# Sliding-window attention stack inside an eight-core megakernel: the residual stream held straight with a shifted copy made by GpSimd, and TensorE, ScalarE and VectorE work reordered around it

**Profiler page.** The page is one execution under the profiler, slowest core; times in us unless marked ns, Lnnn a source line. Parts: engine busy times, 40 slices in busy tenths (PEclk is TensorE's granted clock), DMA queues, the critical chain, the costliest instruction groups (busy, mean ns, idle before and its releaser), DMA issues. The chain is left out here.

```text
span 902.9 us, 18892 instructions; the slowest of 8 cores (892.8 to 902.9 us)
## 1 busy us (share of the span) xinstructions
PE 739.4 (82%) x7234; PEld 526.9 (58%) x7234; DVE 549.6 (61%) x1122; ACT 478.1 (53%) x832; POOL 268.1 (30%) x400
## 2 busy tenths in 40 slices
PE   3979975845999989998976948999899998849678
PEld 3866864633566656665655625666566566538447
DVE  5336322224788887887854446777778888635344
ACT  0533332223777777777752436777777767523432
POOL 5010001313444444444402044444444444200300
PEclk7989996967999999999996979999999999869989
DMA  6336001000225243352115301252525331112100
GB/s 165 99 80 193 2 1 42 2 1 11 64 57 165 56 152 96 111 158 51 42 48 161 113 0 43 51 169 61 163 61 164 88 119 43 48 53 88 52 1 7
DMA packets 34489, 69.56 MB, mean 77 GB/s; under 512 B 8152, under 2 KB 11488, under 8 KB 34400
## 3 DMA queue, kind: packets, MB, share of 16 engines
q1 hardware_dynamic: 34400, 68.35, 25.8%
HBM read 44.61 MB, written 0.13 MB: 50 GB/s over the span
## 5 line engine op out<-in xcount | busy, mean ns | idle before, releaser
L2630 POOL TENSOR_TENSOR stage_cos_k<-stage_raw_k,stack_tables 128x1024 f32<-128x1024 f32 x24 | 56.8, 2365 | 228.5 <-ACT stage_raw_k L2499 228.5
L2535 ACT ACTIVATE stack_kT<-stage_turn 64x512 f32<-64x512 f32 x96 | 56.5, 588 | 27.1 <-PE stage_turn L2349 25.9
L2390 PE MATMUL stage_context_psum<-stack_v_win,stage_probsT 128*32 128x128 f32 x1536 | 53.4, 281 | 20.7 <-ACT stage_probsT L2545 19.3
L2390 PEld LDWEIGHTS stage_context_psum<-stack_v_win,stage_probsT 128*32 128x32 f32 x1536 | 40.2, 111 | 43.9 <-ACT stage_probsT L2545 40.9
L2637 POOL TENSOR_TENSOR stage_sum_k<-stage_cos_k,stage_sin_k 128x1024 f32<-128x1024 f32 x24 | 56.8, 2365 | 1.9
L533 PE MATMUL stage_h_psum<-stage_xT,experts_w_up 128*128 128x256 f32 x192 | 54.1, 408 | 1.9 <-DMA experts_w_down<-in_L_w_down 1.4
L2313 PE MATMUL stage_kv_psum<-stack_wk,stage_z 128*128 128x512 f32 x96 | 51.1, 657 | 3.8 <-PEq L2213 3.8
L2545 ACT ACTIVATE stage_probsT<-stage_team_psum 128x512 f32<-128x512 f32 x48 | 28.3, 589 | 45.7 <-PE stage_team_psum L2376 45.7
L2367 PE MATMUL stage_team_psum<-stack_kT,stage_qT 128*32 128x128 f32 (+1 forms) x1536 | 51.9, 269 | 0.0
L2367 PEld LDWEIGHTS stage_team_psum<-stack_kT,stage_qT 128*32 128x32 f32 x1536 | 39.0, 109 | 22.0 <-issue 22.0
L2408 PE MATMUL stage_team_psum<-stage_ctxT,stack_wo 128*128 128x128 f32 x384 | 48.5, 279 | 0.0
(11 more groups left out here) (360 smaller groups left out, 1753.3 us busy)
## 6 DMA issues: line engine op xcount, KB each, us to landing
stack_v_win<-stage_v SPq DMA_DIRECT2D x144, 128.0 KB, 2.4
stack_wq<-in_T_wq SPq DMA_DIRECT2D x12, 512.0 KB, 6.6
stack_wk<-in_T_wk SPq DMA_DIRECT2D x12, 512.0 KB, 5.0
stack_wv<-in_T_wv SPq DMA_DIRECT2D x12, 512.0 KB, 7.9
stack_wo<-in_T_wo SPq DMA_DIRECT2D x12, 512.0 KB, 8.6
stack_v_win<-stage_v SPq DMA_DIRECT2D x72, 64.0 KB, 2.0
stack_w<-in_T_w SPq DMA_DIRECT2D x12, 341.0 KB, 7.1
stack_w<-in_T_w SPq DMA_DIRECT2D x12, 192.0 KB, 6.9
```

The costliest lines, as they stand in the source:

```text
L2390: ins = nc.tensor.matmul(tiles4(context_psum[:, :])[block_of(b), j, :], probsT[:, m, j, block_of(b)], v_win[:, half_of(step), b, :, GROUPE ...
L2535: nc.scalar.activation(kT[lane, pairs_of(m), h, here(step)], tiles4(turn[:, :])[lane], ACT.Copy).then_inc(att["kT"], 1)
L2630: nc.gpsimd.tensor_tensor(by_head(cos_k[:, :]), by_head(raw_k[:, :]), cos, ALU.mult).then_inc(att["turned_k"], 1)
```

**Starting point.**

- median of 3 runs: 907.84 us (905.34 to 927.16)
- profiled execution: 904.76 us, slowest core's span 902.9 us (cores 892.8 to 902.9)
- granted TensorE clock, mean of each core: 0.928 to 0.939
- busy, share of the span: TensorE 82%, VectorE 61%, ScalarE 53%, GpSimd 30%
- first to last rotation of k in the stack's steps (GpSimd, 24 times): 209.1 to 762.0 us
- one steady step (334.04 to 355.22 us): 21.18 us: TensorE 19.39, VectorE 16.98, ScalarE 15.43, GpSimd 9.24 us busy; granted clock 1.00
- one steady step of the other half (355.22 to 376.40 us): 21.18 us: TensorE 19.38 us busy; granted clock 1.00

**Computes.**

```python
def shift_tokens(t):                       # second half of the features comes from the token before
    a, s = jnp.split(t, 2, -1)
    s = jnp.pad(s, ((0, 0), (1, 0), (0, 0)))[:, :-1]
    return jnp.concatenate([a, s], -1)

def attn_layer(x, Wqkv, qs, ksc, Wo):      # 16 heads of 64, window 32
    q, k, v = split heads of x @ Wqkv      # 128 -> 3 x 1024
    q, k = l2norm(q) * qs, l2norm(k) * ksc, then rotated with scales
    out = local_attention(q, k, v)         # each block of 32 queries sees its own 32 keys and the 32 before
    return out @ Wo                        # 1024 -> 128

def ffn_layer(x, g, bln, W1, b1, W2, b2):
    xn = layernorm(x) * g + bln
    a, gate = jnp.split(xn @ W1 + b1, 2, -1)          # 128 -> 2 x 341
    return a * gelu(gate) @ W2 + b2
...
    for layer in range(6):
        x = shift_tokens(x)
        x = x + attn_layer(x, ...)
        x = x + ffn_layer(x, ...)
```

**Change tried.** The residual is kept straight in a new tile zs, and the shifted tile z, which the projections read, becomes a copy made by GpSimd in two instructions (shift_on). Both residual additions become one VectorE instruction each. The transpose ahead of the layer norm becomes two matmuls with the identity, which apply the shift. The straightening at the end of the stack goes. On TensorE both teams' scores stand in a row at the head of the body, and the q projection is split into two halves, each behind one transpose of probabilities. On ScalarE the raw copy of k is made in halves, the copies of kT and v change places (v is now copied after qT, ahead of the table load for exp; in the very first body it is copied early). GpSimd scales k in halves and takes the layer norm's power ahead of the refinement of q. VectorE takes both shifts first and multiplies q by cos in halves.

```diff
-        z = sb("z", [P, SEQ + 1])
+        z, zs = sb("z", [P, SEQ + 1]), sb("zs", [P, SEQ])
...
-            def project_q(step):
-
-                pe.wait_ge(*att("qT", step))
-                project(step, q_psum, "q")
+                project(step, kv_psum, "k", 0)
+                project(step, kv_psum, "k", 1)
+            def project_q(step, c):
+                if c == 0:
+                    pe.wait_ge(*att("qT", step))
+                project(step, q_psum, "q", c)
...
-                nc.tensor.transpose(fxs_psum, zc[:, layer_of(step) % 2, here(step)], chip.ident[:, :]).then_inc(att["fxs_psum"], 1)
+                pe.wait_ge(*att("zc", step, 1))
+                own, shifted_by_one = zc[:, layer_of(step) % 2, later(step)], zc[:, layer_of(step) % 2, here(step)]
+                nc.tensor.matmul(fxs_psum[:, low], own, chip.ident[:, low], start=True, stop=True)
+                nc.tensor.matmul(fxs_psum[:, high], shifted_by_one, chip.ident[:, high], start=True, stop=True).then_inc(att["fxs_psum"], 1)
...
             def body(s):
 
                 e, u = s, s + 1
+                if runs(e):
+                    score(e, 0)
+                    score(e, 1)
                 if runs(u):
                     project_k(u)
                 if runs(e):
-                    score(e, 1)
                     turn_probs(e, 0)
                 if runs(u):
-                    project_q(u)
+                    project_q(u, 0)
                 if runs(e):
                     weigh(e, 0)
                     turn_probs(e, 1)
+                if runs(u):
+                    project_q(u, 1)
+                if runs(u) and not runs(e):
+                    project_v(u)
+                if runs(e):
                     weigh(e, 1)
                     turn_context(e, 0)
                     turn_context(e, 1)
...
                     to_tokens(e)
                 if runs(u):
                     turn_k(u, 0)
+                if runs(u) and runs(e):
                     project_v(u)
                 if runs(e):
                     turn_normed(e)
...
                     turn_q(u, 1)
                 if runs(e):
                     down(e)
-                if runs(u):
-                    score(u, 0)
...
-            def copy_raw(step):
-
-                act.wait_ge(*att("proj", step, NTH["k"] + 1))
-                if step:
+            def copy_raw(step, c):
+                act.wait_ge(*att("proj", step, c + 1))
+                if step and c == 0:
                     act.wait_ge(*att("turned_k", step, 1 - 2))
-                nc.scalar.activation(raw_k[:, :], flat(kv_psum), ACT.Copy).then_inc(att["raw_k"], 1)
+                nc.scalar.activation(raw_k[:, c * 512:(c + 1) * 512], kv_psum[:, c, :], ACT.Copy).then_inc(att["raw_k"], 1)
...
             def body(s):
 
                 e, u = s, s + 1
                 if runs(e):
                     exponential(e, 0)
                 if runs(u):
-                    copy_raw(u)
-                    squares(u, "k", raw_k[:, :], square_k)
+                    copy_raw(u, 0)
+                    copy_raw(u, 1)
                 if runs(e):
                     copy_probsT(e, 0)
                     exponential(e, 1)
+                if runs(u):
+                    squares(u, "k", raw_k[:, :], square_k)
+                if runs(e):
                     copy_probsT(e, 1)
                 if runs(u):
-                    first_root(u, "k")
                     squares(u, "q", flat(q_psum), square_q)
+                if runs(u) and not runs(e):
+                    copy_v(u)
                 if runs(e):
                     copy_ctxT(e, 0)
+                if runs(u):
+                    first_root(u, "k")
+                if runs(e):
                     copy_ctxT(e, 1)
                 if runs(u):
                     first_root(u, "q")
...
                 if runs(e):
                     normed(e)
                 if runs(u):
-                    copy_v(u)
+                    copy_kT(u, 1)
                 if runs(e):
                     gate(e)
                 if runs(u):
                     copy_qT(u, 0)
-                    copy_kT(u, 1)
                     copy_qT(u, 1)
-                if runs(e) and runs(u):
+                if runs(u) and runs(e):
+                    copy_v(u)
                     ready_exp()
 
             for s in range(-1, STEPS):
                 body(s)
-            straighten()
...
+            def scale_k(step, m):
+                if m == 0:
+                    pool.wait_ge(*att("rnorm", step, NTH["k"] + 1))
+                    pool.wait_ge(*att("turned_k", step, 2))
+                    pool.wait_ge(*att("kT_psum", step))
+                columns, heads = slice(m * 512, (m + 1) * 512), slice(m * 2 * GROUPED, (m + 1) * 2 * GROUPED)
+                by = rnorm["k"][:, heads].rearrange("p (h o) -> p h o", o=1).to_broadcast([P, 2 * GROUPED, LD])
+                nc.gpsimd.tensor_tensor(by_head(rows_k[:, columns]), by_head(sum_k[:, columns]), by, ALU.mult).then_inc(att["rows_k"], 1)
...
+            def shift_on(step):
+                pool.wait_ge(*att("zs", step, 1))
+                if half_of(step) == 0:
+                    pool.wait_ge(*att("proj", step + 1, PROJECTED["v"]))
+                nc.gpsimd.tensor_copy(z[low, here(step)], zs[low, here(step)]).then_inc(att["z"], 1)
+                nc.gpsimd.tensor_copy(z[high, later(step)], zs[high, here(step)]).then_inc(att["z"], 1)
+                pool.wait_ge(*att("z", step, 6))
             def body(s):
 
                 e, u = s, s + 1
                 if runs(u):
                     cos_of_k(u)
+                    sum_of_k(u)
                     clamp(u, "k")
-                    sum_of_k(u)
                     refine(u, "k")
                     clamp(u, "q")
-                    scale_k(u)
+                    scale_k(u, 0)
+                    scale_k(u, 1)
+                if runs(e):
+                    deviation(e)
+                if runs(u):
                     refine(u, "q")
                 if runs(e):
-                    deviation(e)
+                    shift_on(e)
 
             for s in range(-1, STEPS):
                 body(s)
...
-                to = zc[:, layer_of(step) % 2, :]
                 dve.wait_ge(*att("out_psum", step, 1))
-                dve.wait_ge(*att("z", step, 2))
-                nc.vector.tensor_tensor(to[low, here(step)], out_psum[low], z[low, here(step)], ALU.add).then_inc(att["zc"], 1)
-                nc.vector.tensor_tensor(to[high, later(step)], out_psum[high], z[high, later(step)], ALU.add).then_inc(att["zc"], 1)
+                if step >= HALVES:
+                    dve.wait_ge(*att("zs", step - 1))
+                nc.vector.tensor_tensor(zc[:, layer_of(step) % 2, later(step)], out_psum, zs[:, here(step)], ALU.add).then_inc(att["zc"], 1)
...
-                zs = zc[:, layer_of(step) % 2, :]
                 dve.wait_ge(*att("f_psum", step, 1))
-                dve.wait_ge(*att("zc", step, 2))
-                if half_of(step) == 0:
-                    dve.wait_ge(*att("proj", step + 1, NTH["v"] + 1))
-                nc.vector.scalar_tensor_tensor(z[low, here(step)], last_psum[low], b2[low], zs[low, here(step)], ALU.add, ALU.add).then_inc(att["z"], 1)
-                nc.vector.scalar_tensor_tensor(z[high, later(step)], last_psum[high], b2[high], zs[high, later(step)], ALU.add, ALU.add)\
-                  .then_inc(att["z"], 1)
+                dve.wait_ge(*att("zc", step, 1))
+                dve.wait_ge(*att("z", step, 2))
+                nc.vector.scalar_tensor_tensor(zs[:, here(step)], last_psum, b2, zc[:, layer_of(step) % 2, later(step)], ALU.add, ALU.add)\
+                  .then_inc(att["zs"], 1)
...
                 e, u = s, s + 1
                 if runs(e):
+                    shift(e, 0)
+                    shift(e, 1)
                     sum_probs(e, 0)
-                    shift(e, 1)
                 if runs(u):
                     by_sin(u, "k", kv_psum, sin_k)
+                if runs(e):
+                    sum_probs(e, 1)
+                    normal_context(e, 0)
+                if runs(u):
                     norms(u, "k", square_k)
                 if runs(e):
-                    normal_context(e, 0)
-                    sum_probs(e, 1)
                     normal_context(e, 1)
                 if runs(u):
                     norms(u, "q", square_q)
                     by_sin(u, "q", q_psum, sin_q)
                 if runs(e):
                     add_output(e)
+                if runs(u):
+                    cos_of_q(u, 0)
+                if runs(e):
                     statistics(e)
                 if runs(u):
-                    cos_of_q(u)
+                    cos_of_q(u, 1)
                 if runs(e):
                     normalize(e)
                 if runs(u):
...
                     gated(e, 1)
                     gated(e, 2)
                     add_ffn(e)
```

(77 more changed lines are left out.)

7 lines of the change are left out of this document (removed).

**Estimate beforehand.** TensorE was taken to bound the stack (19.39 of 21.18 us a step); the late copy of v adds 1.9 us in 22 steady steps, +42 us, fill and drain give back 2 us or so: 948 us, between 930 and 968.

**Effect.** The edit cost 8.0% of the run time.

The changed kernel takes 978.43 us (median of 4 runs, 978.04 to 985.35) against 908.59 us before: a ratio of 1.0799, 95% interval 1.0733 to 1.0866. It is slower by 70 us; 948 us with a range up to 968 had been forecast.

A forecast was written before the change was run, and what follows sets the result against it.

The forecast's parts named there:

- The main cause: Team 0's weigh in each step: v copied behind both qT copies makes windows land late; TensorE idles 2 to 3.5 us.
- The two saved waits: TensorE's waits for team 1's transposed probabilities (0.7 us, filled) and the residual sum (about 0.3 us less); about 1 us a step.
- The shifted copy by GpSimd: The GpSimd copy that makes the shifted z was to hide behind two scores in a row.
- The DMA term: From the end of the copy of v to the last window landing: 7.7 or 8.6 us, 8.2 on average.
- The sum at full clock: Steady step from weigh to weigh: 13.2 + 0.7 + 1.0 + 8.2 = 23.1 us, where TensorE's work would allow 20.2.
- The count of 22: Number of steady steps that each pay +1.9 us, together +42 us.
- The clock: A lower granted clock after the new idle stretches would raise the time; no size given in the sum.
- the rest of the kernel: The pipeline's fill and drain, without the straightening and with the early first copy, give back 2 us or so.

**Why the prediction was right in its cause and wrong in its size.**

**The main cause.** ScalarE copies v out of PSUM later, behind qT; SyncE's eight or ten window DMAs start later; and the product of probabilities and values of team 0 waits for them. TensorE idles 3.1 us in each steady step, where it had not waited for them before, and for 3 to 6 us afterwards its clock is mostly at half, so that the same work takes longer; the kernel goes from 908.6 to 978.4 us. With the copy of v alone put back the kernel took 919 us; with the late copy alone put into the kernel before it took 1030.9 us. The wait was predicted, with the right engine and place; the clock was left out of the sum.

**The two saved waits: right.** Half of the q projection between transpose and weigh was to take away a wait of 0.7 us a step, and the one-instruction residual sum 0.3 us of another. The trace after shows no wait for team 1's probabilities, and 0.4 us where 0.7 had been. Where no late v stands in the way, a step takes 20.1 us instead of 21.2; 20.2 had been forecast. The shifted copy by GpSimd hides, as forecast: its second instruction ends at 344.3 us, and the projection of k that reads it starts at 345.7 us.

**The DMA term: right.** From the end of the copy of v to the last landing 7.7 us and 8.6 us had been reckoned for the two halves of the tokens, 8.2 on average. On the slowest core of the changed kernel it is 7.0 to 9.1 us to the start of the weigh, 8.1 on average over 22 steps.

**The sum at full clock: right.** A step of 23.1 us had been forecast: 14.9 us from the weigh to the end of the copy of v, and 8.2 for the windows. In a step where the changed kernel kept the full clock the first part took 15.0 us. With two matmuls laid into the idle stretch three cores kept it in all 22 such parts, and their steps averaged 23.0 to 23.3 us. The count of 22 was right too: counted from weigh to weigh, 22 steps have a late copy.

**The clock: this step failed.** The prediction named a lower granted clock after the idle stretches as something that "would raise" the time, but put it at nothing in its sum, and its range ended at 968 us. In fact the clock fell to 0.50 around 17 of the 22 late weighs of the slowest core, and came back 3 to 6 us after the weigh had started (7.5 us behind the last step of each stack). A weigh then takes up to 1.94 us instead of 1.08, and the way from the weigh to the end of the copy of v up to 17.9 us instead of 15.0; its average over the 22 steps is 16.3 us, where 14.9 stood in the sum. So a step from weigh to weigh takes 24.35 us, not 23.1, against 21.1 before. Times 22 this is 71 us, where 42 had been forecast, and it is nearly all of the 73 us by which the span of that core grew (902.9 to 976.2 us); the rest of the kernel, which was to give back 2 us, took 2 more. By the other count, TensorE's busy time grew by 37.5 us for all but the same work and its idle time by 36: wait and clock loss are of one size here. What shows that it was the clock and no longer chain: one and two useless matmuls of about 1 us laid into each idle stretch bring the kernel down to 973.0 and 963.3 us, where added work could only have raised it, and the time at half clock in the stacks down from 69 to 96 us a core to 34 to 48 and 18 to 31.

**What stays open.** With three added matmuls the kernel took 986 us, and with v copied early 919 us rather than the 885 to 898 expected. In the profiled runs of both, and with one added matmul, four to six cores ran at a granted clock of 0.81, neither of the two levels, for 147 to 159 us of the first stack (with three added, two cores in the second as well), without an idle stretch to account for it: steps of 23.3 us where their neighbours took 20.1, and of 26.4 where they took 22.8. In the profiled runs of the kernel before, of the changed one, of the one with the late copy alone and of the one with two added matmuls no core did so within a stack.

What sets the level of 0.81 off is open, but it is not what these edits add. With one and with three added matmuls it began 14 to 16 us behind the first rotation of k of a stack, nearly 30 us ahead of the first added matmul. With v copied early it began ahead of the first copy that the edit moves (247.3 and 256.3 us on core 2). Up to the first added matmul the order of work is that of the changed kernel, whose eight profiled cores had none of it, so the same order meets it in one execution and not in another. It also came ahead of the first stack, between 29 and 190 us, where no edit reaches: on two cores with v copied early and on two with the late copy alone, some 130 us each, which delayed the first rotation of k by 15 to 19 us. That the dense second step of the changed order helps to bring it on (TensorE busy for 96% of it, 91% before) is possible and not shown. So the 986 us is not the price of the third matmul: its two cores without the level of 0.81 took 944.9 and 957.6 us, where the eight with two added took 936.8 to 958.7.

The Trainium skill, "TensorE: Matmul & The Clock Gate", section "Part 1: The HAM clock gate (the "warmup" mystery)", describes a limiter that takes a whole die of four cores to 13/16 of the clock, 1.95 GHz. The level of 0.81 in the rows agrees; that a die goes as a whole does not: with v copied early, cores 2, 3, 6 and 7 were slowed and 0, 1, 4 and 5 were not, and here the measurement decides.

**What to carry to other kernels.**

Before an instruction is moved later, look for what hangs behind it on queues that are not in the busy shares: here one ScalarE copy of 1 us gates about 6 us of DMA issues and 2 us of landing, and of the 9.3 us between the copy and the weigh only about 1 us was to spare. Where TensorE will newly idle for 2 to 4 us in each step, price the clock as well: read from a row at half clock how long the following work takes, and add it to the sum and not only to the range, above all where that work stands in the loop that sets the step. And when an order looks 5% better on one core, look at the granted clock of all of them, and at when it fell, before believing the gain or blaming the edit.

**What the runs showed of the hardware.**

Around 17 of 22 waits of 1.9 to 5.4 us on the slowest core the clock went to 0.50, in some of them only up to 1.5 us after work had resumed, and it was back at 1.00 mostly 3 to 6 us after the weigh had started. In the steps shown this cost 1.4 to 2.6 us of added busy time each (20.8 to 22.0 us a step where the full clock gave 19.4). A granted clock of 0.81, held for 147 to 159 us in a stack, came over cores in pairs (0 and 1, 2 and 3, 4 and 5, 6 and 7), sometimes one pair of a die and not the other, and ended while the steps went on with the same work. Useless matmuls of about 1 us each (1.1, 2.0 and 2.8 us for one, two and three at full clock), laid where TensorE would wait anyway, gave 5 us back with one and 15 us with two; the kernel with three took 986 us, with six cores at 0.81 from before its first added matmul.
